# Down products on plain fp32 operands, one step behind the weighing

### What does this kernel compute?

```python
h = patches @ W + b + positions            # and a class token per image
h = h + linear_attention(layernorm(h))     # 12 heads, q and k L1-normalized
x = layernorm(h)
idx, w = route(x)                          # sigmoid scores, 2 of 4 groups, 4 of 16 experts
c = (one_hot(idx, 16) * w[..., None]).sum(1)
hid = silu(einsum('th,ehi->tei', x, gWg) + gbg) * (einsum('th,ehi->tei', x, gWu) + gbu)
moe = einsum('te,teh->th', c, einsum('tei,eih->teh', hid, gWd) + gbd)
shared = (silu(x @ sWg + sbg) * (x @ sWu + sbu)) @ sWd + sbd
return h + moe + shared
```

### What was edited?

The down products take the weighed block and the down weights as they are, in fp32: one matmul instruction of the program in place of three. The splits of the weighed block and of the down weights go, with their buffers and semaphores; VectorE writes the weighed block into its place among four block slots (three before), and waits for the down products that free a slot instead of for the low part. The down products come one step after the last weighing of their block, still no earlier than step 13 + m. The splits of the down bias stay.

```diff
-            down.setdefault(max(when[w] + 2 + (m == MB - 3), ROUTE_AT + m), []).append((m, list(tiles)))
+            down.setdefault(max(when[w] + 1, ROUTE_AT + m), []).append((m, list(tiles)))
...
-T_SLOTS, S_SLOTS, H_SLOTS, BLOCK_SLOTS, UP_SLOTS = 12, 2, 3, 3, 3
+T_SLOTS, S_SLOTS, BLOCK_SLOTS, UP_SLOTS = 12, 2, 4, 3
...
-        hid_hi = sb("hid_hi", [128, BLOCK_SLOTS, T], f32r)
-        hid_lo = sb("hid_lo", [128, BLOCK_SLOTS, T], f32r)
+        hid = sb("hid", [128, BLOCK_SLOTS, T])
...
-                pe.wait_ge(s_hid_hi, upto + 1)
-                pe.wait_ge(s_hid_lo, upto + 1)
+                if m == 0:
+                    pe.wait_ge(s_down_in, 16)
+                pe.wait_ge(s_hid, upto + 1)
                 for t in tiles:
                     a, n = TILES[t]
-                    for i, (x, w) in enumerate(((hid_hi, down_hi), (hid_hi, down_lo), (hid_lo, down_hi))):
-                        last = pe.matmul(gather(t), x[0:r, m % BLOCK_SLOTS, a:a + n], w[0:r, m, :], start=False,
-                                         stop=(m == MB - 1 and i == 2), skip_group_check=True)
+                    last = pe.matmul(gather(t), hid[0:r, m % BLOCK_SLOTS, a:a + n], down_raw[0:r, m, :], start=False,
+                                     stop=(m == MB - 1), skip_group_check=True)
...
-            def high_hid(w):
...
-            def split_down(i):
...
-            def low_down(i):
...
-                for w in WEIGH_AT[step]:
-                    m, j = UNITS[WEIGHED[w]]
-                    (a, n), r = PARTS[j], rows_of(m)
-                    pool.wait_ge(s_hid_hi, w + 1)
-                    low(hid_lo[0:r, m % BLOCK_SLOTS, a:a + n], hid[0:r, w % H_SLOTS, 0:n],
-                        hid_hi[0:r, m % BLOCK_SLOTS, a:a + n], s_hid_lo)
...
-                if w >= H_SLOTS:
-                    dve.wait_ge(s_hid_lo, w - H_SLOTS + 1)
+                if m >= BLOCK_SLOTS:
+                    dve.wait_ge(s_block_down, m - BLOCK_SLOTS + 1)
                 if m >= SHARED_MB:
                     dve.wait_ge(s_spread_ps, w - N_SHARED_UNITS + 1)
-                    dve.tensor_tensor(hid[0:r, w % H_SLOTS, 0:n], prod[0:r, u % T_SLOTS, 0:n],
+                    dve.tensor_tensor(hid[0:r, m % BLOCK_SLOTS, a:a + n], prod[0:r, u % T_SLOTS, 0:n],
                                       ps[0:r, 7, 0:n], ALU.mult).then_inc(s_hid, 1)
```

More of the change, by code:

```diff
@@ L79 @@
 SPLIT_AT.update({2 * m - SPLIT_AHEAD: m for m in range(8, MB)})
-DOWN_CHUNKS = [0, 3, 7, 10]
-DOWN_SPLIT_AT = {14: 2, 16: 3}
 def by_vector(u):
@@ L144, in tower @@
         moe_lo = sb("moe_lo", [128, MOE_SLOTS, 512], f32r)
-        down_hi = sb("down_hi", [128, MB, D], f32r)
-        down_lo = sb("down_lo", [128, MB, D], f32r)
         down_b_hi = sb("down_b_hi", [CROWS, D], f32r)
@@ L196, in tower @@
         up_b = sb("up_b", [128, UP_SLOTS, PART_MAX])
-        hid = xw_raw[:, :, :].rearrange("p i n -> p (i n)")[:, 0:H_SLOTS * PART_MAX]
-        hid = hid.rearrange("p (s t) -> p s t", t=PART_MAX)
-        hid_hi = sb("hid_hi", [128, BLOCK_SLOTS, T], f32r)
-        hid_lo = sb("hid_lo", [128, BLOCK_SLOTS, T], f32r)
+        hid = sb("hid", [128, BLOCK_SLOTS, T])
         ps = ctx.enter_context(nc.psum_tensor("ps", [128, 8, 512], f32))
@@ L251, in tower @@
         s_sig, s_gated, s_prod, s_hid = sem("s_sig"), sem("s_gated"), sem("s_prod"), sem("s_hid")
-        s_hid_hi, s_hid_lo = sem("s_hid_hi"), sem("s_hid_lo")
         s_up_copied, s_prod_pool = sem("s_up_copied"), sem("s_prod_pool")
@@ L544, in down @@
                 upto = LAST_OF[m] if TILES[tiles[-1]][0] >= PARTS[1][0] else FIRST_OF[m]
-                if m in DOWN_CHUNKS:
-                    pe.wait_ge(s_down_hi, 2 + DOWN_CHUNKS.index(m))
-                    pe.wait_ge(s_down_lo, 2 + DOWN_CHUNKS.index(m))
-                pe.wait_ge(s_hid_hi, upto + 1)
-                pe.wait_ge(s_hid_lo, upto + 1)
+                if m == 0:
+                    pe.wait_ge(s_down_in, 16)
+                pe.wait_ge(s_hid, upto + 1)
                 for t in tiles:
                     a, n = TILES[t]
-                    for i, (x, w) in enumerate(((hid_hi, down_hi), (hid_hi, down_lo), (hid_lo, down_hi))):
-                        last = pe.matmul(gather(t), x[0:r, m % BLOCK_SLOTS, a:a + n], w[0:r, m, :], start=False,
-                                         stop=(m == MB - 1 and i == 2), skip_group_check=True)
+                    last = pe.matmul(gather(t), hid[0:r, m % BLOCK_SLOTS, a:a + n], down_raw[0:r, m, :], start=False,
+                                     stop=(m == MB - 1), skip_group_check=True)
                     if m == MB - 1:
@@ L733, in copy_up @@
                                bias=col("up_b")[0:r, m:m + 1]).then_inc(s_up_copied, 1)
-            def split_down(i):
-                a, n = (DOWN_CHUNKS + [MB])[i:i + 2]
-                act.activation(down_hi[:, a:n, :], down_raw[:, a:n, :], ACT.Copy).then_inc(s_down_hi, 1)
             act.wait_ge(s_idle, 1)
@@ L776, in _ @@
             act.activation(down_b_hi[:, :], down_b_raw[:, :], ACT.Copy).then_inc(s_down_hi, 1)
-            act.wait_ge(s_down_in, 16)
-            split_down(0)
-            split_down(1)
             act.activation(spread_sb[:, :], spread_raw, ACT.Copy).then_inc(s_spread, 1)
@@ L797, in _ @@
             for step in range(STEPS):
-                if step >= 1:
-                    for w in WEIGH_AT[step - 1][1:]:
-                        high_hid(w)
                 if 3 <= step < NU:
@@ L811, in _ @@
                     scores_of(1)
-                for w in WEIGH_AT[step][:1]:
-                    high_hid(w)
                 if step in SPLIT_AT:
                     split_moe(SPLIT_AT[step])
[L816 to L819, removed]
         @block.gpsimd
@@ L856, in low_tok @@
                                    split_f[0:n, t % 3, 0:128], ALU.subtract).then_inc(s_tok_lo, 1)
-            def low_down(i):
-                a, n = (DOWN_CHUNKS + [MB])[i:i + 2]
-                pool.wait_ge(s_down_hi, i + 2)
-                low(down_lo[:, a:n, :], down_raw[:, a:n, :], down_hi[:, a:n, :], s_down_lo)
             def mask_groups():
@@ L930, in _ @@
             low(down_b_lo[:, :], down_b_raw[:, :], down_b_hi[:, :], s_down_lo)
-            low_down(0)
             root_of(5)
@@ L936, in _ @@
             low_tok(6)
-            low_down(1)
             root_of(7)
@@ L956, in _ @@
                     pool.tensor_tensor(p, p, up_b[0:r, i % UP_SLOTS, 0:n], ALU.mult).then_inc(s_prod_pool, 1)
-                for w in WEIGH_AT[step]:
-                    m, j = UNITS[WEIGHED[w]]
-                    (a, n), r = PARTS[j], rows_of(m)
-                    pool.wait_ge(s_hid_hi, w + 1)
-                    low(hid_lo[0:r, m % BLOCK_SLOTS, a:a + n], hid[0:r, w % H_SLOTS, 0:n],
-                        hid_hi[0:r, m % BLOCK_SLOTS, a:a + n], s_hid_lo)
                 if step in SPLIT_AT:
                     split_moe(SPLIT_AT[step])
-                if step in DOWN_SPLIT_AT:
-                    low_down(DOWN_SPLIT_AT[step])
         @block.vector
@@ L1140, in weigh @@
                 m, j = UNITS[u]
-                n, r = PARTS[j][1], rows_of(m)
+                (a, n), r = PARTS[j], rows_of(m)
                 if u in BY_POOL:
@@ L1145, in weigh @@
                     dve.wait_ge(s_prod, by_vector(u))
-                if w >= H_SLOTS:
-                    dve.wait_ge(s_hid_lo, w - H_SLOTS + 1)
+                if m >= BLOCK_SLOTS:
+                    dve.wait_ge(s_block_down, m - BLOCK_SLOTS + 1)
                 if m >= SHARED_MB:
                     dve.wait_ge(s_spread_ps, w - N_SHARED_UNITS + 1)
-                    dve.tensor_tensor(hid[0:r, w % H_SLOTS, 0:n], prod[0:r, u % T_SLOTS, 0:n],
+                    dve.tensor_tensor(hid[0:r, m % BLOCK_SLOTS, a:a + n], prod[0:r, u % T_SLOTS, 0:n],
                                       ps[0:r, 7, 0:n], ALU.mult).then_inc(s_hid, 1)
                 else:
-                    dve.tensor_copy(hid[0:r, w % H_SLOTS, 0:n], prod[0:r, u % T_SLOTS, 0:n]).then_inc(s_hid, 1)
+                    dve.tensor_copy(hid[0:r, m % BLOCK_SLOTS, a:a + n],
+                                    prod[0:r, u % T_SLOTS, 0:n]).then_inc(s_hid, 1)
             def take_scores():
```

### What did one profiled run look like?

One profiled execution on the slowest core, in us unless ns is written; L12 is line 12 of the kernel. 1 busy time (PEld: TensorE's weight loads), 2 busy tenths in 40 slices (PEclk: granted clock), 3 DMA queues, 4 the chain that ended last, 5 costly groups with the idle time before them and its releaser, 6 DMA issues.

```text
span 135.3 us, 2599 instructions
## 1 busy us (share of the span) xinstructions
PE 123.8 (92%) x886; PEld 107.1 (79%) x886; DVE 74.7 (55%) x227; ACT 60.4 (45%) x145; POOL 77.7 (57%) x115
## 2 busy tenths in 40 slices
PE   7589949999999998799897799999999999999991
PEld 2279939897887897688796798788888988988890
DVE  0058997265328756975969655543345344474532
ACT  4002563725767423675585526355244435242410
POOL 5013855827988384474489863957956543532430
PEclk9999999999999999999999999999999999999997
DMA  4999985000276000000500000000000000000004
GB/s 134 287 366 418 415 298 242 0 0 2 27 236 191 18 0 5 0 0 0 155 2 5 0 0 0 0 5 0 0 0 0 5 2 0 0 5 0 0 2 134
DMA packets 3621, 10.00 MB, mean 74 GB/s; under 512 B 390, under 2 KB 1399, under 8 KB 3480
## 3 DMA queue, kind: packets, MB, share of 16 engines
q1 hardware_dynamic: 3608, 9.84, 21.1%
HBM read 9.38 MB, written 0.45 MB: 73 GB/s over the span
## 4 chain that ended last, share of the span: by engine, by line
PE 63%; DVE 15%; ACT 6%; DMA 5%; issue 5%; POOL 2%; SPq 2%; DVEq 0%; ACTq 0%
PE ps L332 30%; PE ps L553 17%; PE ps L519 6%; DMA small_sb<-in_small 5%; PE ps L437 3%; PE ps L420 2%; POOL down_lo L834 1%; ACT sig_g L707 1%; PE ps L457 1%; DVE wide L1123 1%; DVE root L1001 1%; PE ps L373 1%; DVE stats L998 1%; DVE normed L1019 1%; DVE root L1013 1%
## 5 line engine op out<-in xcount | busy, mean ns | idle before, releaser
L332 PE MATMUL ps<-x1T,moe_hi 128*128 128x256 f32 (+3 forms) x168 | 41.5, 313 | 1.5 <-DVE wide L1123 0.8
L834 POOL TENSOR_TENSOR hid_lo<-xw_raw,hid_hi 128x256 fp32r<-128x256 f32 (+3 forms) x28 | 23.0, 824 | 24.2 <-ACT hid_hi L722 24.2
L332 PE MATMUL ps<-x1T,moe_lo 128*128 128x256 f32 (+3 forms) x112 | 33.0, 298 | 0.0
L332 PEld LDWEIGHTS ps<-x1T,moe_hi 128*128 128x128 f32 (+1 forms) x168 | 28.2, 184 | 4.7 <-issue 2.0
L1150 DVE TENSOR_TENSOR xw_raw<-wide,ps 128x256 f32<-128x256 f32 (+1 forms) x24 | 11.0, 460 | 26.5 <-PE ps L519 26.5
L707 ACT ACTIVATE sig_g<-ps,small_sb 128x256 f32<-128x256 f32 (+3 forms) x28 | 14.0, 504 | 18.8 <-PE ps L332 18.4
L332 PEld LDWEIGHTS ps<-x1T,moe_lo 128*128 128x128 f32 (+1 forms) x112 | 20.7, 185 | 0.1
L553 PE MATMUL ps<-down_hi,hid_hi 128*128 128x192 f32 (+2 forms) x70 | 19.5, 278 | 0.0
L722 ACT ACTIVATE hid_hi<-xw_raw 128x256 fp32r<-128x256 f32 (+3 forms) x28 | 12.6, 450 | 15.1 <-DVE xw_raw L1150 14.1
L553 PE MATMUL ps<-down_lo,hid_hi 128*128 128x192 f32 (+2 forms) x70 | 18.9, 270 | 0.0
L553 PE MATMUL ps<-down_hi,hid_lo 128*128 128x192 f32 (+2 forms) x70 | 18.9, 269 | 0.0
(11 more groups left out here) (116 smaller groups left out, 211.1 us busy)
## 6 DMA issues: line engine op xcount, KB each, us to landing
moe_raw<-in_moe_w SPq DMA_DIRECT2D x7, 512.0 KB, 3.6
patch_sb<-in_down_w SPq DMA_DIRECT2D x1, 1344.0 KB, 6.0
patch_sb<-in_patches SPq DMA_DIRECT2D x3, 384.0 KB, 5.9
xw_raw<-in_x_w SPq DMA_DIRECT2D x1, 592.0 KB, 7.2
patch_sb<-in_patch_w SPq DMA_DIRECT2D x2, 288.0 KB, 3.7
small_sb<-in_small SPq DMA_DIRECT2D x1, 422.5 KB, 7.7
patch_sb<-in_patches SPq DMA_DIRECT2D x2, 192.0 KB, 3.7
out_tokens<-h_tok SPq DMA_DIRECT2D x2, 192.0 KB, 2.1
```

Source lines behind the costliest of these rows:

```text
L332: last = pe.matmul(o, a, b, start=(i == 0), stop=(i == len(terms) - 1))
L834: pool.tensor_tensor(o, x, hi.bitcast(f32), ALU.subtract).then_inc(done, 1)
```

### How fast was the old version?

| | |
|---|---|
| time, median of 3 | 138.23 us (136.83 to 139.85) |
| profiled execution: span | 135.3 us, mean granted clock 0.995 |
| PE busy, 80 to 130 us | 50.0 of 50 us |
| PE busy, 72 to 80 us | 6.51 of 8 us |
| PE idle before the turning of the combine weights (L526, 75.1 us) | 1.3 us |
| weighing on VectorE, L1150 | 24 x 460 ns |
| hid_hi on ScalarE, L722 | 28 x 450 ns, 12.6 us |
| hid_lo on GpSimd, L834 | 28 x 824 ns, 23.0 us |
| down products, L553 | 3 x 70 matmuls |
| VectorE, input of the root that follows the second split of down weights (L1010) | starts at 49.46, takes 0.15 us |

### What happened to the run time?

The kernel now needs 1.2% more time.

The changed kernel took 138.81 us in the median of four executions (138.47 to 139.22), against 137.66 us (136.83 to 139.85, four executions) for the kernel before. The ratio is 1.0123, with a 95% interval from 1.0068 to 1.0179. The comparison leaves out executions more than 1.5% above the fastest of the same kernel, as it does 139.85 us.

The account below looks back on a forecast made before the run. The prediction took TensorE as full from 75 to 132 us, so only its own time counts there. Terms -0.7 - 0.3 + 0.2 + 0.3 gave about -0.5 us, a little more for freed engines: 137.5 us, range 135.8 to 139.2.

Parts of the forecast that it names:

- a little more for the freed engines: Unsized extra gain beyond about -0.5 us, from ScalarE and GpSimd losing about 13 and 23 us of splitting, nearly all off the path.
- TensorE's own time for the products: Down products over 14 blocks: two fp32 passes for three, 1.62 us a block against about 1.6, between 0 and +0.3 us.
- The waits at the heads of blocks, -0.7 us: Heads of four down groups: TensorE's 0.7 us of waiting for the high part would go.
- The way to slower that the prediction feared: Block heads: fp32 weight loads not hidden or waits for weighing, some 0.2 us for each of 14 blocks, ending at 140.5 us.
- The root of the layer norm, -0.3 us: With the 1.79 us down-weight split ahead of it gone, the root starts about 0.3 us earlier, VectorE's input being ready only at 49.61.
- The end, +0.3 us: Last weighing, about 0.5 us plus spread and signals, covered by only two tiles' products, 0.65 us: 0.3 us of waiting added.
- the routing chain run through GpSimd's mask: After the layer norm's root, routing was said to run through GpSimd's mask, which loses nothing; no gain was counted there.

### Why was the prediction wrong about the direction and nearly right about the change?

**The measured slowdown is not the change's.** The prediction was 137.5 us, 0.7 us below the 138.23 that it started from, within a range of 135.8 to 139.2. Measured was 138.81 us, 1.2% above the kernel before. The main cause is TensorE's granted clock. All four executions of the changed kernel had, by their mean clocks of 0.975 to 0.988, at least one spell at 1.2 GHz, the lower of the two levels. In the profiled one it fell at 46 to 50 us, and a stretch with the same instructions as before took 3.73 us in place of 2.17. Run again, the changed kernel had 5 of 12 executions at full clock and a median of 137.73 us, with a ratio to before of 0.996 (0.991 to 1.001); the kernel before had 15 of 47 at full clock. With idle products in TensorE's early pauses, 12 of 12 executions stayed at 0.997 or more, within 137.08 to 138.09 us. So the spells hang on pauses and narrow products that both kernels have, and which executions get one is chance as far as these runs tell: one execution of the kernel before had a spell at 19 to 23 us, behind pauses of 1.08 and 0.83 us, and another had none, with 0.94 and 0.83 us at the same places. The Trainium skill's page "TensorE: Matmul & The Clock Gate", Part 1, calls the warm-up at a kernel's start "run-variable". The traces agree: the first six patch passes took 1.21 us in one execution of the kernel before and 2.07 in another. The page says it of the start alone; here the spells further in differ from one execution to the next as well.

Two things stay open. Spells came in 11 of 16 executions of the changed kernel and 32 of 47 of the kernel before, so a small effect of the change on how often they come is not ruled out. And where they fall may have moved: in the three profiles with a spell of the changed kernel and of variants without added idle products it began at 46 us, and in the one of the kernel before that had a spell at 19 us.

**At equal clock the change gains 0.64 us** (137.19 to 136.55 us, two standard errors 0.25), against a forecast sum of 0.5 and a little more for the freed engines. That agreement is partly luck, since the sum was made of other terms than the real ones, as the traces of two executions at full clock show, one of each kernel.

**The step that failed** is that the sum put TensorE's clock at nothing: the argument was made from one profile at a mean clock of 0.995, as if every execution ran so. In its place the runs showed a term of 1.4 us for a spell (137.19 to 138.56 us in the kernel before), which is more than the whole change is worth, and all four executions of the comparison had it. Three times of before, 136.83, 138.23 and 139.85 us, lay 3 us apart, six times the effect that was forecast; that was the sign that something outside the dependency chain moved the time.

**TensorE's own time for the products: right.** Three fp32r passes against two fp32 passes were forecast to cost between 0 and +0.3 us over all blocks. A block went from 1.58 to 1.62 us (1.79 to 1.82 behind a spread), and the stretch from the first down product to the last that the closing additions wait for went from 53.02 to 53.31 us. A third fewer passes bought nothing.

**The waits at the heads of blocks, -0.7 us: wrong.** The trace put 0.7 us of idle time of weight loads at four heads down to the high part, and 0.5 us at three more to nothing. All seven gaps of 0.16 to 0.17 us are still there, with no high part left. They were no wait for the split: each stands right behind a spread, in both kernels. The way to slower that the prediction feared, 0.2 us of new waiting at the head of each of 14 blocks, did not come either.

**The root of the layer norm, -0.3 us: right.** The split ahead of it took 1.79 us, but VectorE's input was ready late; the normalization that follows started 0.33 us earlier (51.21 to 50.88), 0.11 of which was already there at the first projection.

**The end, +0.3 us: too large.** The last weighing ended at 130.41 us, and the first pass that needs it, the fifth of the last block, started at 130.47. The last block's ten passes took 1.68 us from the first start to the last, where another block behind a spread took 1.57. So two tiles' products nearly covered the last weighing, and one step less of lag cost 0.11 us.

**Missed: -0.74 us in the routing.** The prediction saw the routing chain run through GpSimd's mask, which loses nothing, and left the rest at a little more for the freed engines. But a subtraction of GpSimd's ran beside VectorE's weight sum, and the two subtractions pushed its multiplications beside the combine product and its low part. All three took longer there: the weight sum 0.54 us in place of 0.32, the combine product 0.62 in place of 0.24, its low part 0.38 in place of 0.24. With GpSimd's subtractions alone put back the weights were done 5.31 us after the start of the search (5.08 before, 4.35 changed), and the weight sum took 1.24 us. In every trace the weight sum ends within 0.08 us behind the end of a GpSimd instruction, as if it waited such an instruction out. The Trainium skill's page "GPSIMD Engine Reference", section 1, says that GpSimd shares its SBUF interfaces with VectorE, with contention where a VectorE instruction has two SBUF inputs or runs in a 2-port mode. The rows agree for the combine product and its low part, which have two inputs; the weight sum has one, and no run here shows its mode.

The rest adds up, in one execution of each kernel: 0.11 us of start and 0.22 of the root, then 0.74 less in the routing less 0.15 lost on the way to the search, 0.93 in all at the first down product (79.02 to 78.09 us, with rounding); 0.29 lost behind it leaves the 0.64 at the end of the products that the closing additions wait for (132.04 to 131.40).

### What carries over to other kernels?

Before a change of less than two per cent is believed, sort the executions of both kernels by the granted clock of the engine that bounds them, and compare equal with equal; a median of a few executions may hold nothing else than the share of disturbed ones. Where TensorE's early pauses can be filled with idle products, the spread may go: here it was 1 us, against over 5 us for the kernel before on the same chip, for an estimated 0.7 us of time. When an engine loses work, look not only at its own chain but at what it ran beside: the gain here was on another engine, which the relieved one had been holding up.

### What did the runs show of the hardware that was not expected?

- TensorE fell to 1.2 GHz for some 3.4 us in the midst of work, at places that differ between executions: 19 to 23 us in the kernel before, 46 to 50 us in the changed one, 9 to 12 and 23 to 26 us in one with added idle products. The stretch ahead of it held waits in one case (1.08 and 0.83 us between 17 and 20 us), narrow products of 37 columns in another.
- A VectorE operation on five numbers a partition took 0.32 us when GpSimd's instruction had 0.29 us left to run, 0.54 us when a subtraction had 0.46 us left, and 1.24 us when GpSimd went from a subtraction into a product; in each case it ended within 0.08 us behind the end of a GpSimd instruction.
- A plain fp32 product of 192 columns appears as two passes of 0.162 us, and an fp32r one as one pass of 0.111: two of the first cost about what three of the second do.
